# Attention scores from two float32r parts in four 32-row groups, instead of three bf16 parts over 96 rows

### What does this kernel compute?

```python
H, D, LAT, KPH = 16, 256, 128, 8
Q = (hs @ q_w + q_b).reshape(B, S, H, HD).transpose(0, 2, 1, 3)
K = (hs @ k_w + k_b).reshape(B, S, H, KPH).transpose(0, 2, 1, 3)
V = (hs @ v_w + v_b).reshape(B, S, H, KPH).transpose(0, 2, 1, 3)
scores = jnp.einsum('bhsk,bhtk->bhst', Q[..., :KPH], K) / math.sqrt(KPH)
attn = jax.nn.softmax(scores, axis=-1)
ao = jnp.einsum('bhst,bhtv->bhsv', attn, V)
```

### Which lines change?

Q and K are split into two float32r parts (one rounding, one remainder). Three products of parts make 24 rows for a head, and two rows for the negative maximum, against rows of ones in K, make 26. The 16 heads are laid out over four groups of 32 partitions, four heads in each (the columns of the weights are permuted in the preparation for this), so that a score matmul uses 24 or 26 rows of one group. The order of the maximum tiles becomes that of the weight tiles, two groups apart. A stack of Q and one of K hold all heads of an element; there are three of each in place of two, loaded whole. GpSimd fills the K stacks with ones at the start; the DMA fills of constant rows are gone. The splits are two instructions in place of four, and the maxima are transposed by float32 matmuls.

```diff
-    PARTS = 3
-    TERMS = [(0, 0), (1, 0), (2, 0), (0, 1), (1, 1), (0, 2)]
-    K_TERMS, K_MAX = len(TERMS) * KPH, 96
+    PARTS, ROW_GROUP, STACKS = 2, 32, 3
+    Q_LOADS, K_LOADS = ((0, 0, 2), (2, 0, 1)), ((0, 0, 1), (1, 0, 2))
+    K_MAX = 3 * KPH
     K_EXP = K_MAX + PARTS
...
+    def max_tile(i):
+        q, j = divmod(i, PER_Q)
+        return q, j // HQ, (j + 2) % HQ
...
-        qres, kres = sb("qres", [P, S]), sb("kres", [P, S])
-        q3, k3 = sb("q3", [P, PARTS, S], BF16), sb("k3", [P, PARTS, S], BF16)
-        QS = [sb(f"QS{i}", [K_EXP, H, S], BF16) for i in range(2)]
-        KS = [sb(f"KS{i}", [K_EXP, H, S], BF16) for i in range(2)]
+        q3, k3 = sb("q3", [P, PARTS, S], F32R), sb("k3", [P, PARTS, S], F32R)
+        QS = [sb(f"QS{i}", [P, QUARTERS, S], F32R) for i in range(STACKS)]
+        KS = [sb(f"KS{i}", [P, QUARTERS, S], F32R) for i in range(STACKS)]
         V = [sb(f"V{i}", [P, T, H, PV_W]) for i in range(2)]
         M = sb("M", [P, T, H])
-        mres = sb("mres", [P, T, HH])
-        m3 = sb("m3", [P, T, PARTS, HH], BF16)
-        mT = sb("mT", [PARTS * HH, S], BF16)
+        m3 = sb("m3", [P, T, HQ, PARTS, 2], F32R)
+        mT = sb("mT", [PARTS * HH, S])
...
-        def fill_constant_rows(eng, i):
-            rows = slice(K_TERMS, K_MAX)
-            for to in (QS[i], KS[i]):
-                eng.dma_start(to[rows, :, :], zero_b[rows, :].unsqueeze(1).to_broadcast([K_MAX - K_TERMS, H, S])) \
-                   .then_inc(constant_rows[i], 16)
-            eng.dma_start(KS[i][K_MAX:K_EXP, :, :].rearrange("p h (x y) -> p (h x) y", y=P),
-                          w["ones_b"][K_MAX:K_EXP, :].unsqueeze(1).to_broadcast([PARTS, H * S // P, P])) \
-               .then_inc(constant_rows[i], 16)
+        def load_stack(eng, stack, source, loads):
+            for g in range(HQ):
+                for n, part, count in loads:
+                    rows = slice(g * ROW_GROUP + n * KPH, g * ROW_GROUP + (n + count) * KPH)
+                    eng.dma_start(stack[rows, :, :].bitcast(F32),
+                                  source[g, part:part + count].rearrange("c k q t -> (c k) q t")).then_inc(stack_loaded, 16)
...
-            def stack_half(a, half, par, free):
-                if free is not None:
-                    wait(sp, sce_filled, free)
-                if half == 0:
-                    sp.wait_ge(split_stored, a * 32 + 32)
-                heads = slice(half * H // 2, (half + 1) * H // 2)
-                for n, (i, j) in enumerate(TERMS):
-                    at = slice(n * KPH, (n + 1) * KPH)
-                    both = ((QS[par], q_scr[i]), (KS[par], k_scr[j]))
-                    for to, source in both[:1] if a == START else both:
-                        sp.dma_start(to[at, heads, :], source.rearrange("(h k) t -> k h t", k=KPH)[:, heads, :]) \
-                          .then_inc(half_loaded[half], 16)
-            def maxima(a, half, par):
+            def load_stacks(a):
+                if a - STACKS >= START:
+                    sp.wait_ge(sce_filled, (a - STACKS + 1) * SC)
+                sp.wait_ge(ones_ready, nth * STACKS + min(a - START + 1, STACKS))
+                sp.wait_ge(split_stored, (a + 1) * SPLIT)
+                load_stack(sp, QS[a % STACKS], q_scr, Q_LOADS)
+                if a > START:
+                    load_stack(sp, KS[a % STACKS], k_scr, K_LOADS)
+            def store_parts(scr, parts):
+                for g in range(HQ):
+                    sp.dma_start(scr[g].rearrange("c k q t -> (k q) c t"),
+                                 parts[g * ROW_GROUP:(g + 1) * ROW_GROUP, :, :].bitcast(F32)).then_inc(split_stored, 16)
+            def maxima(a, half):
                 sp.wait_ge(mT_ready, a * HALVES + half + 1)
                 sp.dma_start(m_scr[half], mT[:, :]).then_inc(m_stored, 16)
                 sp.wait_ge(m_stored, (a * HALVES + half) * 16 + 16)
-                sp.dma_start(QS[par][K_MAX:K_EXP, half * HH:(half + 1) * HH, :],
-                             m_scr[half].rearrange("(c h) t -> c h t", h=HH)).then_inc(m_loaded[half], 16)
+                for g in range(HQ):
+                    at = g * ROW_GROUP + K_MAX
+                    sp.dma_start(QS[a % STACKS][at:at + PARTS, half * 2:(half + 1) * 2, :].bitcast(F32),
+                                 m_scr[half].rearrange("(g c q) t -> g c q t", g=HQ, c=PARTS)[g]).then_inc(m_loaded[half], 16)
...
-                    sp.dma_start(q_scr.rearrange("c r t -> r c t"), q3[:, :, :]).then_inc(split_stored, 16)
+                    store_parts(q_scr, q3)
                     sp.wait_ge(k3_ready, f + 1)
-                    sp.dma_start(k_scr.rearrange("c r t -> r c t"), k3[:, :, :]).then_inc(split_stored, 16)
-                    stack_half(f, 0, par_f, e * SC + SC // 2 if e is not None else None)
+                    store_parts(k_scr, k3)
+                    load_stacks(f)
                 if s is not None:
-                    maxima(s, 0, par_s)
-                if f is not None:
-                    stack_half(f, 1, par_f, (e + 1) * SC if e is not None else None)
...
+            for i in range(STACKS):
+                pool.memset(KS[(START + i) % STACKS][:, :, :].bitcast(F32), 1.0).then_inc(ones_ready, 1)
...
-                s = StepsFrom(pool, pool_front, a * 6 - (nth + begun) * 3, 3 + begun * 3)
-                wait(pool, split_stored, a * 32)
-                both = ((qf, qres, q3, q_ready, q3_ready), (kf, kres, k3, k_ready, k3_ready))
-                for whole, rest, parts, ready, done in both[1:] if a == START else both:
+                s = StepsFrom(pool, pool_front, a * 2 - (nth + begun), 1 + begun)
+                wait(pool, split_stored, a * SPLIT)
+                both = ((qf, q3, q_ready, q3_ready), (kf, k3, k_ready, k3_ready))
+                for whole, parts, ready, done in both[1:] if a == START else both:
                     pool.wait_ge(ready, a + 1)
                     s.own(pool.tensor_tensor(parts[:, 0, :], whole[:, :], nothing, ALU.add))
-                    s.own(pool.tensor_tensor(rest[:, :], whole[:, :], parts[:, 0, :], ALU.subtract))
-                    s.own(pool.tensor_tensor(parts[:, 1, :], rest[:, :], nothing, ALU.add))
-                    pool.tensor_tensor(parts[:, 2, :], rest[:, :], parts[:, 1, :], ALU.subtract).then_inc(done, 1)
+                    pool.tensor_tensor(parts[:, 1, :], whole[:, :], parts[:, 0, :], ALU.subtract).then_inc(done, 1)
...
                 dve.wait_ge(scm_filled, a * SC + i + 1)
-                h, t = i // T, i % T
+                q, t, g = max_tile(i)
+                h = head(q, g)
                 dve.tensor_reduce(M[:, t, h:h + 1], SCM[(a * SC + i) % 3][:, :], AX.X, ALU.max).then_inc(scm_drained, 1)
             def split_maxima(a, half, s, n):
-                mh = M[:, :, half * HH:(half + 1) * HH]
+                mh = M[:, :, half * HH:(half + 1) * HH].rearrange("p t (g q) -> p t g q", q=2)
                 if n == 0:
                     dve.wait_ge(scm_drained, a * SC + (half + 1) * PER_HALF)
                     wait(dve, mT_filled, a * HALVES + half)
-                    s.own(dve.tensor_scalar(m3[:, :, 0, :], mh, -1.0, None, ALU.mult))
+                    s.own(dve.tensor_scalar(m3[:, :, :, 0, :], mh, -1.0, None, ALU.mult))
                 if n == 1:
-                    s.own(dve.scalar_tensor_tensor(mres[:, :, :], mh, -1.0, m3[:, :, 0, :], ALU.mult, ALU.subtract))
-                if n == 2:
-                    s.own(dve.tensor_copy(m3[:, :, 1, :], mres[:, :, :]))
-                if n == 3:
-                    dve.tensor_tensor(m3[:, :, 2, :], mres[:, :, :], m3[:, :, 1, :], ALU.subtract).then_inc(m3_ready, 1)
+                    dve.scalar_tensor_tensor(m3[:, :, :, 1, :], mh, -1.0, m3[:, :, :, 0, :], ALU.mult,
+                                             ALU.subtract).then_inc(m3_ready, 1)
             def evacuate_mT(a, half):
                 dve.wait_ge(mT_filled, a * HALVES + half + 1)
                 wait(dve, m_stored, (a * HALVES + half) * 16)
-                dve.tensor_copy(mT[:, :], SIDE[1].bitcast(BF16)[0:PARTS * HH, 0:S]).then_inc(mT_ready, 1)
+                dve.tensor_copy(mT[:, :], SIDE[1][0:PARTS * HH, 0:S]).then_inc(mT_ready, 1)
...
-            def score_for_max(a, i, par):
-                if i == 0 and a < START + 2:
-                    pe.wait_ge(constant_rows[a % 2], CONSTANT)
-                if i % PER_HALF == 0:
-                    pe.wait_ge(half_loaded[i // PER_HALF], (a + 1) * HALF)
+            def score_for_max(a, i):
+                if i == 0:
+                    pe.wait_ge(stack_loaded, (a + 1) * STACK)
                 wait(pe, scm_drained, a * SC + i - 2)
-                h, t = i // T, i % T
-                pe.matmul(SCM[(a * SC + i) % 3][:, :], QS[par][0:K_MAX, h, t * P:(t + 1) * P], KS[par][0:K_MAX, h, :],
+                q, t, g = max_tile(i)
+                rows, par = slice(g * ROW_GROUP, g * ROW_GROUP + K_MAX), a % STACKS
```

(112 more changed lines are left out.)

### What does the profiler show before the change?

The page is one execution under the profiler, slowest core; times in us unless marked ns, Lnnn a source line. Parts: engine busy times, 40 slices in busy tenths (PEclk is TensorE's granted clock), DMA queues, the critical chain, the costliest instruction groups (busy, mean ns, idle before and its releaser), DMA issues. The chain is left out here.

```text
span 2141.9 us, 38745 instructions
## 1 busy us (share of the span) xinstructions
PE 1853.7 (87%) x12392; PEld 1029.7 (48%) x12392; DVE 1538.2 (72%) x3941; ACT 926.1 (43%) x1694; POOL 604.0 (28%) x789
## 2 busy tenths in 40 slices
PE   4899999999759995999999973799999999679990
PEld 2433333332258883666666662133333332268880
DVE  2778898888346664788888772778889888446665
ACT  1056666666612222444444421056666666612220
POOL 2222233331246662000000001222323331246660
PEclk9789999999979997999999986599999999879995
DMA  8426333321022224111110004536333321123227
GB/s 191 83 53 138 69 57 76 69 53 24 22 76 72 72 72 139 41 41 41 41 41 11 11 11 97 91 66 139 65 69 56 76 56 20 31 88 121 81 71 245
DMA packets 146420, 154.12 MB, mean 72 GB/s; under 512 B 18829, under 2 KB 134541, under 8 KB 145869
## 3 DMA queue, kind: packets, MB, share of 16 engines
q1 hardware_dynamic: 122406, 107.60, 22.7%
q0 software_dynamic: 12928, 34.49, 4.8%
q10 hardware_dynamic: 10886, 9.55, 2.0%
HBM read 86.75 MB, written 58.34 MB: 68 GB/s over the span
## 5 line engine op out<-in xcount | busy, mean ns | idle before, releaser
L615 DVE TENSOR_REDUCE f_M<-bank 128x1 f32<-128x512 f32 x1024 | 671.9, 684 | 184.2 <-PE bank L898 174.2
L525 ACT ACTIVATE f_PT<-bank 128x512 f32<-128x512 f32 x1024 | 565.9, 607 | 264.2 <-PE bank L917 259.3
L898 PE MATMUL bank<-f_KS,f_QS 96*128 96x512 bf16 x1024 | 409.2, 405 | 58.1 <-DVE f_M L615 28.1
L917 PE MATMUL bank<-f_QS,f_KS 99*128 99x512 bf16 x1024 | 383.1, 387 | 27.0 <-ACT f_PT L525 16.8
L917 PEld LDWEIGHTS bank<-f_QS,f_KS 99*128 99x128 bf16 x1024 | 100.0, 100 | 390.0 <-ACT f_PT L525 276.2
L927 PE MATMUL bank<-f_PT,f_V 128*32 128x512 f32 x2048 | 273.9, 605 | 0.0
L898 PEld LDWEIGHTS bank<-f_KS,f_QS 96*128 96x128 bf16 x1024 | 101.6, 100 | 178.6 <-DVE f_M L615 115.9
L1164 PE MATMUL bank<-f_room,f2m_gT 128*128 x568 | 137.1, 385 | 0.3
L1164 PE MATMUL bank<-f_room,f1m_gT 128*128 x568 | 137.3, 385 | 0.1
L454 POOL DMA_INDIRECT routed_rows<-f_AO,f_rows_i x128 | 123.5, 965 | 42.1 <-issue 42.1
L1102 ACT ACTIVATE f1m_gT<-f1m_hb 128x512 f32<-128x512 f32 x71 | 44.7, 630 | 161.0 <-DVE f1m_hb L1126 157.4
(11 more groups left out here) (256 smaller groups left out, 3060.1 us busy)
## 6 DMA issues: line engine op xcount, KB each, us to landing
f_QS<-q_parts SPq DMA_DIRECT2D x192, 64.0 KB
f_KS<-k_parts SPq DMA_DIRECT2D x168, 64.0 KB
xr<-f_xr SPq DMA_DIRECT2D x16, 512.0 KB, 3.2
f_room<-in_L_ffn_w SPq DMA_DIRECT2D x2, 4096.0 KB, 22.9
fc_rows<-expert_rows SPq DMA_DIRECT2D x16, 512.0 KB, 9.8
la_rows<-expert_rows POOLq DMA_DIRECT2D x14, 512.0 KB, 5.2
q_parts<-f_q SPq DMA_DIRECT2D x16, 384.0 KB, 2.5
k_parts<-f_k SPq DMA_DIRECT2D x16, 384.0 KB, 2.5
```

What stands on the lines that cost most here:

```text
L525: act.activation(PT[:, i % 8, :], score_bank(e, i)[:, :], ACT.Exp).then_inc(probs_ready, 1)
L615: dve.tensor_reduce(M[:, t, h:h + 1], SCM[(a * SC + i) % 3][:, :], AX.X, ALU.max).then_inc(scm_drained, 1)
L898: pe.matmul(SCM[(a * SC + i) % 3][:, :], QS[par][0:K_MAX, h, t * P:(t + 1) * P], KS[par][0:K_MAX, h, :], start=True, stop=True).then_inc(s ...
L917: pe.matmul(score_bank(a, i)[:, :], KS[par][0:K_EXP, h, t * P:(t + 1) * P], QS[par][0:K_EXP, h, :], start=True, stop=True).then_inc(sce_fi ...
```

### How long did it take before?

| what | value |
|---|---|
| time, median of 3 runs (range) | 2147.48 us (2145.99 to 2149.07) |
| span of the profiled execution | 2141.9 us |
| TensorE matmul busy | 1853.7 us (87%) |
| VectorE busy | 1538.2 us (72%) |
| ScalarE busy | 926.1 us (43%) |
| GpSimd busy | 604.0 us (28%) |
| row maxima L615, VectorE | 671.9 us, 1024 of 684 ns |
| score matmuls L898 and L917, TensorE | 409.2 us and 383.1 us, 1024 each |
| DMA moved | 154.12 MB in 146420 packets |

### Faster or slower?

The edit cost 16.8% of the run time.

The kernel after takes 2505.71 us, median of 4 runs (2493.85 to 2521.76), against 2147.78 us of before: a ratio of 1.1677 (95% interval 1.1629 to 1.1724), 358 us slower. Its profiled execution spans 2499.2 us. Where the runs of a kernel lie more than 1.5% apart, only those within 1.5% of its fastest are compared.

The account below looks back on a forecast made before the run. VectorE's reductions were to become the limit in attention. Fourteen turns at 4.7 us saved 66 us, the start cost 6 and loads saved 2: 2147 - 66 + 6 - 2 gives 2085 us, 8 times in 10 between 2035 and 2150.

Parts of the forecast that it names:

- all of the sum: Whole kernel: 2147 - 66 + 6 - 2 gives 2085 us, with score matmuls at the pace of the trace before.
- VectorE, which was to become the limit: Attention stages: VectorE's 64 reductions of 0.684 us a turn stay, so it bounds the turn and at best its wait goes.
- 28 us of scores a turn: Attention turns: 128 score matmuls starting 0.22 us apart take some 28 us; overlap in different row groups brings this towards 14.
- 4 us of VectorE's wait: Attention turns: half of VectorE's 8.0 us wait for score matmuls goes; groups with projections stay bound by TensorE.
- The small terms: Start, splits and loads: 6 us lost to bias loads, 0.7 us a turn gained by fewer splits, 2 us by loads.
- The start was to cost 6 us: Kernel start: sixteen small K bias loads on SyncE's queue add 6 us; the sixteen for Q took 5.83 us to issue.
- Two splitting instructions fewer: Attention turns: two fewer per half, at 0.17 us each, give 0.7 us more a turn.
- The 2 us for loads with fewer packets: First turns: loads with fewer packets help a little, counted as 2 us off the kernel.
- The named way to the other side: Attention scores: float32r matmuls neither overlap nor keep bf16 pace, or weight loads take 190 ns; about 2450 us; slower 0.17.
- the slack: Attention turns: unquantified allowance taken off the 27 us more a turn in reaching about 2450 us.

### Why was the prediction wrong?

**Main cause: TensorE's clock.** The change moves the score matmuls from 96 and 99 rows of the array to 24 and 26, and from then on the granted clock falls to 1.2 GHz again and again through both attention stages. Its mean between 250 and 500 us is 0.69 of full speed, before 1.00. At the low level everything on TensorE slows, also what the change never touched: the weighing of V takes 1.94 us instead of 1.07 for a group (four score tiles for the weights, four for the maxima), and a group 4.56 us instead of 3.09. Two runs show cause and effect. With three matmuls over the whole array added in the gaps of six groups a turn (the work on one batch element), whose results are overwritten, the kernel got faster, from 2505.7 to 2330.2 us, with the clock at 0.88. And the kernel before with nothing changed but the zero rows left out (48 and 51 rows in place of 96 and 99, same bf16 type, order and columns, and the same 0.22 us from score to score at full clock) fell to a clock of 0.64 and took 2586.3 us, 439 us more. Not all of its 439 us is the clock: its group with the projections of Q and K took 7.37 us at full clock, instead of 6.29.

**It is not idleness.** The overlap leaves TensorE waiting for ScalarE, and that was our first explanation. It fell. With the two kinds of scores put on the same row group TensorE waited less (6.6 us of 250 instead of 20.1), and the clock was still lower (0.56) and the kernel slower (2815.1 us). In the kernel before with 48 and 51 rows TensorE was busy 248.9 of 250 us at a clock of 0.64, and one of the falls came behind 60 us at full clock of which it was busy 59.06. So the row of busy time, 87% before and 86% after, says nothing here; the row of the clock does. That kernel and the kernel before differ in the rows under the score matmuls, and busy time did not tell them apart. The Trainium skill, TensorE: Matmul & The Clock Gate, Part 1 ("What's actually happening"), says that the gate follows how busy TensorE has been; a low clock at 248.9 of 250 busy us differs from that, and the measurement decides.

**The step that failed first: all of the sum was priced at full clock.** The prediction took the pace of the scores in the trace of before, at 2.4 GHz, for the pace after. It named no way for the clock to fall, though the change takes away three quarters of the rows under the costliest matmuls of the stage. In its place the runs showed a mean clock of 0.69; one full turn took 85.5 us at 0.65, where the same turn took 61.2 us before at 1.00 and 66.2 us at 0.95 with the added matmuls. VectorE, which was to become the limit, idled 83.0 of 250 us instead of 31.9.

**28 us of scores a turn were to fall towards 14 by overlap, and 4 us of VectorE's wait with them.** The overlap came: four scores start within 0.01 us. The Trainium skill, TensorE: Matmul & The Clock Gate ("Why this matters for your kernels"), says that matmuls in distinct row groups run concurrently and start at most 4 ns apart; the trace, to its 0.01 us, agrees. The overlap gave nothing in the groups compared, even at full clock. In groups with projections only two scores stand together, and two float32r matmuls side by side take 0.43 us, as long as two bf16 ones in turn at 0.22 us. The way back from a whole-array matmul also costs more: from one projection to the next scores 1.06 us instead of 0.86. After the change the weight load for these scores starts with them (327.00 us), before it started 0.42 us ahead (324.44 for 324.86 us). The type is not the reason, as bf16 scores over 48 and 51 rows show the same 1.06 us. So the group with the projections of Q and K takes 6.94 us at full clock instead of 6.29. In the groups without projections four scores go in 0.43 us instead of 0.88, but TensorE then waits for ScalarE to empty one of two banks, and the group lasts 3.09 us, before 3.10. So the groups compared show +0.65 us a turn at full clock, not -4 us.

**The small terms.** The start was to cost 6 us and cost 10.6 us: the sixteen loads of the K bias were sized by the 5.83 us that those of the Q bias took to issue before, and took 11.9 us. Those of the Q bias, now strided too, took 12.5 us; whether the stride or the two queues issuing at once makes them slower, no run separates. Two splitting instructions fewer on VectorE gave nothing that shows, since VectorE had idle time to spare. The 2 us for loads with fewer packets show in no run.

**The named way to the other side** gave about 2450 us, near the measured 2505.7, by luck: its mechanism is mostly not there. It was scores that don't overlap, at 0.43 us each, or slow weight loads. The scores overlap; the float32r pace and the slower weight load (180 ns at full clock against 97) are real, but with bf16 parts in the same row groups the kernel still took 2371.4 us at a clock of 0.61. Its sum, 27 us more in each of 14 turns, is 376 us and would make 2523 us; the slack that brings it to 2450 was not worked out.

**What stays open.** How the 358 us divide exactly: added matmuls in nine groups and more turns brought 2320.7 us at a clock of 0.90, not the full clock, so the part that would remain at full clock was not measured. The start is 10.6 us of it, and the projection groups, at full clock, 14 x 0.65 = 9 us. The two full turns looked at with the added matmuls took 62.1 us at a clock of 0.97 and 66.2 us at 0.95, against 63.3 and 61.2 us before, so what is left near full clock was between -1.2 and +5.0 us a turn there, the added work included. Why fewer rows bring the clock down is open as well. Leaving out the zero rows also changed the way between scores and whole-array matmuls (1.06 us instead of 0.86), so that switching could be the reason in place of the rows themselves. It is the less likely one: the matmuls added between two sets of scores make more such switches, and the clock stayed (0.68 with one matmul in each gap, a single run) or rose (0.88 with three). And the rows of the scores are not all of it: in the turn with maxima alone the clock stood at 0.50 after the change, with and without the added matmuls (98 to 172 us), and for a part of that turn before the change too (90 to 110 us), with 96 rows under the scores.

### What carries over to other kernels?

Before packing small contractions into row groups, ask whether TensorE's clock stands at full speed only with the very matmuls that are to shrink: here 48 rows of zeros under each score matmul were worth 439 us. Compare the clock row, not only the busy rows, of before and after; a duration that nearly doubles on lines that nobody touched is the sign. And overlap on one engine is worth only what the next one in the rhythm can take: here the exponentials and two banks held the group at 3.09 us.

### What did the runs show of the hardware?

- Bf16 score matmuls over 48 and 51 rows left the clock at a mean of 0.64 with TensorE busy 248.9 of 250 us; the same matmuls over 96 and 99 rows, half of them zeros, had it at 1.00 with 235.4 us busy. One fall to 1.2 GHz came behind 60 us at full clock with TensorE busy for 59.06.
- A set of two or of four float32r matmuls of 512 columns in different row groups releases TensorE 0.43 us after its start at full clock; two bf16 ones in the same place 0.31 us, and whole-array bf16 matmuls follow each other by 0.22 us.
- Adding 252 whole-array matmuls sped the changed kernel up by 175 us, from 2505.7 to 2330.2; one in place of three in each gap left the clock where it was (0.68 against 0.69, a single run).
